# Recurrent products in one PSUM region, high half of the state first, and feed-forward work spread between half steps

## The diff under test

`ps_r`, `ps_z` and `ps_c` become one region of 4 x 64 columns. A product has 48 matmuls of 64 columns. First come all that need only the high half of the data, then a wait for the low half, then the 16 with the low half. VectorE adds the projection in one operation. The high half is written directly (not cast from the full value), ahead of the full value, and TensorE waits for it (`rh_hi`, `h_hi`) to start. All four `lo_xr` are VectorE's. The lists of ScalarE and VectorE are reordered.

```
-                        pe.matmul(ps_step[:, :, m], wt[w][:, 0, k, rows], data[:, :, k], start=k == 0, stop=False)
-                        mm = pe.matmul(ps_step[:, 0, m], wt[w][:, 1, k, rows], data[:, 0, k], start=False,
-                                       stop=k == KT - 1)
+            def step_product(ps_step, w, data, lo_ready, n, done):
+                def one(wp, dp, k, m, first=False, last=False):
+                    return pe.matmul(ps_step[:, m], wt[w][:, wp, k, m * P:(m + 1) * P], data[:, dp, k],
+                                     start=first, stop=last, skip_group_check=True)
+                for m in range(KT):
+                    for k in range(KT):
+                        one(0, 0, k, m, first=m == 0 and k == 0)
+                        one(1, 0, k, m)
+                pe.wait_ge(lo_ready, n)
+                for m in range(KT):
+                    for k in range(KT):
+                        mm = one(0, 1, k, m, last=k == KT - 1)
                 mm.then_inc(done, 1)
...
+            def reset_product(g, s):
+                pe.wait_ge(h_hi, products(g, s))
+                step_product(ps_r, "u_r", last_state(s), h_ready, products(g, s), r_acc)
...
+                pe.wait_ge(rh_hi, products(g, s))
+                step_product(ps_c, "u_h", rh_parts, rh_ready, products(g, s), c_acc)
...
-                dve.scalar_tensor_tensor(dst, ps_step[:, 1], unscale[:, i:i + 1], at_step(proj, s), ALU.mult, ALU.add)\
-                    .then_inc(part, 1)
-                dve.wait_ge(part, products(g, s))
-                dve.scalar_tensor_tensor(dst, ps_step[:, 0], unscale[:, i:i + 1], dst, ALU.mult, ALU.add)\
+                dve.scalar_tensor_tensor(dst, ps_step, unscale[:, i:i + 1], at_step(proj, s), ALU.mult, ALU.add)\
                     .then_inc(done, 1)
...
+            def reset_state(g, s):
+                n = products(g, s)
+                dve.wait_ge(r_sig, n)
+                dve.tensor_tensor(rh_parts[:, 0], rg, state, ALU.mult).then_inc(rh_hi, 1)
                 dve.tensor_tensor(rg, rg, state, ALU.mult).then_inc(rh_full, 1)
+                dve.wait_ge(rh_hi, n)
                 dve.wait_ge(rh_full, n)
-                dve.tensor_copy(rh_parts[:, 0], rg).then_inc(rh_hi, 1)
-                dve.wait_ge(rh_hi, n)
                 dve.tensor_tensor(rh_parts[:, 1], rg, rh_parts[:, 0], ALU.subtract).then_inc(rh_ready, 1)
...
+                dve.scalar_tensor_tensor(at_step(hist[:, 0], s), hc, STATE_SCALE, kept, ALU.mult, ALU.add).then_inc(h_hi, 1)
                 dve.scalar_tensor_tensor(state, hc, STATE_SCALE, kept, ALU.mult, ALU.add).then_inc(state_done, 1)
```

More of the change, by code:

```diff
@@ L554, in condition @@
                     for k in range(KT):
-                        mm = pe.matmul(ps_step[:, 0, m], w[:, k, m * P:(m + 1) * P], ys[:, k], start=k == 0,
+                        mm = pe.matmul(ps_step[:, m], w[:, k, m * P:(m + 1) * P], ys[:, k], start=k == 0,
                                        stop=k == KT - 1)
@@ L746, in window @@
                 hi_xk(q, 1)
+                prev_gate(q, 0)
                 prev_key(q, 2)
+                reset_gate(g, 2)
+                hi_xk(q, 2)
                 prev_key(q, 3)
-                hi_xk(q, 2)
-                reset_gate(g, 2)
+                update_gate(g, 2)
+                prev_gate(q, 1)
                 hi_xk(q, 3)
-                update_gate(g, 2)
+                hi_xr(q, 0)
+                tanh(g, 2)
+                prev_gate(q, 2)
+                hi_xr(q, 1)
+                prev_gate(q, 3)
+                reset_gate(g, 3)
+                hi_xr(q, 2)
+                update_gate(g, 3)
+                hi_xr(q, 3)
                 if first:
@@ L791, in window @@
                 tanh(g, 5)
+                reset_gate(g, 6)
                 if proj:
@@ L934, in window @@
                 keep(g, 1)
+                keep(g, 2)
+                keep(g, 3)
                 if first:
                     split_weight("gate")
[L937 to L940, removed]
                 for m in range(KT):
@@ L1173, in window @@
                 reset(g, 1)
+                update(g, 1)
                 lo_xk(q, 0)
-                update(g, 1)
                 take_cond(q, 1)
@@ L1181, in window @@
                 mix_key(q, 2)
+                reset_pre(g, 2)
                 take_cond(q, 3)
+                reset_state(g, 2)
+                update(g, 2)
                 mix_key(q, 3)
-                reset(g, 2)
                 lo_xk(q, 2)
-                update(g, 2)
+                mix_gate(q, 0)
                 lo_xk(q, 3)
-                mix_gate(q, 0)
+                candidate_pre(g, 2)
                 mix_gate(q, 1)
-                new_state(g, 2)
+                blend(g, 2)
                 lo_xr(q, 0)
+                mix_gate(q, 2)
                 lo_xr(q, 1)
-                mix_gate(q, 2)
+                reset_pre(g, 3)
                 mix_gate(q, 3)
-                reset(g, 3)
+                reset_state(g, 3)
                 update(g, 3)
+                lo_xr(q, 2)
+                lo_xr(q, 3)
                 new_state(g, 3)
@@ L1206, in window @@
                 take_value(q, 0)
+                reset_pre(g, 6)
                 take_value(q, 1)
+                reset_state(g, 6)
+                update(g, 6)
                 if proj:
                     lo_x(g + 1, 0)
-                reset(g, 6)
-                if proj:
                     lo_x(g + 1, 1)
-                update(g, 6)
+                candidate_pre(g, 6)
+                take_value(q, 2)
+                blend(g, 6)
                 if proj:
@@ L1216, in window @@
                     lo_x(g + 1, 3)
-                take_value(q, 2)
-                new_state(g, 6)
+                reset_pre(g, 7)
                 take_value(q, 3)
-                reset(g, 7)
+                reset_state(g, 7)
                 update(g, 7)
@@ L1241, in final @@
                     mix_gate(q, m)
-                    if m < 2:
-                        lo_xr(q, m)
+                    lo_xr(q, m)
                 for m in range(KT):
@@ L1280, in _ @@
             dve.wait_ge(zc_done, 1)
+            dve.tensor_scalar(at_step(hist[:, 0], 0), hc, STATE_SCALE, None, ALU.mult).then_inc(h_hi, 1)
             dve.tensor_scalar(state, hc, STATE_SCALE, None, ALU.mult).then_inc(state_done, 1)
-            split_state(0, 1)
+            state_low(0, 1)
             scale("u_r")
```

88 lines of the change are left out of this document (25 added, 63 removed).

## What the kernel has to compute

```
z = sigmoid(x_t @ W_z + h @ U_z + cond @ C_z + b_z)
r = sigmoid(x_t @ W_r + h @ U_r + cond @ C_r + b_r)
hh = tanh(x_t @ W + (r * h) @ U + cond @ C + b)
h = (1 - z) * h + z * hh                        # 128 steps, one after the other
x = x + cumsum(h_t @ W_attn.T + bias)           # over the 512 features
y = ((x * cond * s) @ weight) * d               # "cond" product, s a constant, d per output column
xk = mu_k * y + (1 - mu_k) * y_prev;  xr = mu_r * y + (1 - mu_r) * y_prev
x = x + sigmoid(xr @ W_r'.T) * (relu(xk @ W_k.T)**2 @ W_v.T)   # "gate", "key", "value"
```

## Where the time went without the edit

| | us |
|---|---|
| runs | 2216.47, 2220.19, 2232.82; median 2220.19 |
| profiled execution | 2220.89 |
| its span, first to last instruction | 2219.1 |
| TensorE busy (matmuls) | 2026.3, 91% |
| weight loads busy | 1647.4, 74% |
| VectorE busy | 1371.5, 62% |
| ScalarE busy | 569.0, 26% |
| POOL busy | 496.5, 22% |

### Its profile

One profiled execution on the slowest core, in us unless ns is written; L12 is line 12 of the kernel. 1 busy time (PEld: TensorE's weight loads), 2 busy tenths in 40 slices (PEclk: granted clock), 3 DMA queues, 4 the chain that ended last, 5 costly groups with the idle time before them and its releaser, 6 DMA issues.

```text
span 2219.1 us, 44471 instructions
## 1 busy us (share of the span) xinstructions
PE 2026.3 (91%) x18480; PEld 1647.4 (74%) x18480; DVE 1371.5 (62%) x2509; ACT 569.0 (26%) x1071; POOL 496.5 (22%) x481
## 2 busy tenths in 40 slices
PE   8859898999999999898999989999998999989988
PEld 7657777877777787777777777787767777777766
DVE  3776757566565755747566565765747566566663
ACT  2232313132131312313132131312313132131323
POOL 0130513204031130403204031230403204031222
PEclk9979999999999999999999999999999999999999
DMA  7220443514334252333514334252333514334341
GB/s 268 96 83 14 174 131 96 190 58 138 105 119 155 77 163 86 124 125 95 190 56 145 104 117 153 76 169 80 123 126 98 188 57 145 106 115 152 95 135 57
DMA packets 81686, 265.18 MB, mean 120 GB/s; under 512 B 9185, under 2 KB 9313, under 8 KB 78946
## 3 DMA queue, kind: packets, MB, share of 16 engines
q1 hardware_dynamic: 81506, 262.32, 36.6%
HBM read 232.93 MB, written 29.36 MB: 118 GB/s over the span
## 4 chain that ended last, share of the span: by engine, by line
PE 62%; DVE 28%; ACT 6%; issue 4%; DVEq 0%; DMA 0%; POOL 0%; SPq 0%; ACTq 0%
PE ps L347 15%; PE ps L349 15%; PE ps L348 15%; PE ps_r L356 4%; DVE raw L1082 4%; PE ps_c L356 3%; DVE work L987 3%; DVE work L984 3%; PE ps_z L356 3%; DVE work L1018 2%; DVE x_parts L1050 2%; PE ps_r L357 2%; DVE hist L1028 2%; DVE work L1021 2%; PE ps_c L357 2%
## 5 line engine op out<-in xcount | busy, mean ns | idle before, releaser
L927 POOL TENSOR_TENSOR work<-work 128x256 f32<-128x256 f32 x127 | 104.6, 824 | 1449.5 <-ACT work L639 1449.5
L347 PE MATMUL ps<-x_parts,home 128*128 128x512 f32 x1024 | 413.8, 404 | 10.3 <-DVE home L1147 5.3
L349 PE MATMUL ps<-x_parts,home 128*128 128x512 f32 x1024 | 402.1, 393 | 0.0
L348 PE MATMUL ps<-x_parts,home 128*128 128x512 f32 x1024 | 401.5, 392 | 0.0
L639 ACT ACTIVATE work<-work 128x256 f32<-128x256 f32 x254 | 105.9, 417 | 825.2 <-DVE work L987 825.1
L356 PE MATMUL ps_r<-hist,w_u_r 128*128 128x128 f16 x2032 | 202.6, 226 | 95.7 <-DVE hist L1028 91.5
L356 PEld LDWEIGHTS ps_r<-hist,w_u_r 128*128 128x128 f16 x2032 | 182.1, 101 | 141.2 <-DVE hist L1028 123.4
L356 PEld LDWEIGHTS ps_c<-rh_parts,w_u_h 128*128 128x128 f16 x2032 | 178.8, 100 | 80.2 <-DVE rh_parts L1002 51.4
L356 PE MATMUL ps_c<-rh_parts,w_u_h 128*128 128x128 f16 x2032 | 198.3, 224 | 43.8 <-DVE rh_parts L1002 41.0
L347 PEld LDWEIGHTS ps<-x_parts,home 128*128 128x128 f32 x1024 | 194.5, 190 | 49.8 <-issue 9.3
L349 PEld LDWEIGHTS ps<-x_parts,home 128*128 128x128 f32 x1024 | 193.9, 189 | 42.2
(11 more groups left out here) (127 smaller groups left out, 3783.3 us busy)
## 6 DMA issues: line engine op xcount, KB each, us to landing
home<-kept_cond SPq DMA_DIRECT2D x60, 512.0 KB, 4.1
home<-kept_key SPq DMA_DIRECT2D x60, 512.0 KB, 4.7
home<-kept_gate SPq DMA_DIRECT2D x60, 512.0 KB, 3.9
home<-kept_value SPq DMA_DIRECT2D x60, 512.0 KB, 3.9
home<-kept_w_r SPq DMA_DIRECT2D x56, 512.0 KB, 4.1
home<-kept_w_z SPq DMA_DIRECT2D x56, 512.0 KB, 3.9
raw<-x SPq DMA_DIRECT2D x64, 256.0 KB, 4.2
x<-x SPq DMA_DIRECT2D x64, 256.0 KB, 5.3
```

The source lines that it names most:

```text
L347: pe.matmul(ps_tile, w(0, k, m), data[:, 0, k], start=first, stop=False, **group)
L348: pe.matmul(ps_tile, w(0, k, m), data[:, 1, k], start=False, stop=False, **group)
L349: return pe.matmul(ps_tile, w(1, k, m), data[:, 0, k], start=False, stop=last, **group)
L927: pool.tensor_tensor(kept, zg, state, ALU.mult).then_inc(zh_done, 1)
```

## On the chip

Faster: a run takes 6.0% less time than it did.

The changed kernel takes 2089.4 us (median of 4 runs, 2080.2 to 2092.4) against 2219.7 us on the same chip: ratio 0.9396, 95% interval 0.9346 to 0.9445, so 6.0% faster. In a later comparison on one chip the same kernel came to 0.9376 (0.9348 to 0.9403). The profiled execution has a span of 2090.6 us, 128.5 less than before; 2105 us was forecast, within a range of 2070 to 2160.

What follows compares the result with a forecast made beforehand. TensorE was taken as busy 91% of the span, but late VectorE work set about a third of its end. Loop -93, setup -9, window 1 -5, last stretches -10, outside products +2: -115, giving 2105 us, range 2070 to 2160.

Steps and rivals of the forecast that it cites:

- Terms 1 to 3: Loop steps: 1.25 us less vector work, high half 1.25 us earlier, reordered queues; 97 of 103.5 us lost come back.
- the four places named: TensorE's waits in each loop window: candidate of step 2 (2.01 us), reset_update of steps 3, 4, 7 (1.92, 2.19, 1.29).
- The residual: Step 4 of each loop window: low half up to 1 us late, 0.5 us of wait left.
- Term 2: TensorE's product start: high half 1.25 us earlier; low half 0.9 us behind it, just covered by 0.93 us of matmuls.
- That sign: VectorE's busy time: a fall of about 150 us would show the forecast right.
- Term 4: Recurrent products of 48 matmuls: 29 ns each, +0.027 us a product, +10 us, 8 in the loop; upper bound 42.7 ns.
- rival C: All 381 products: weight load sets the spacing; at 42.7 ns +249 us, 2354 us, 6% slower; chance 0.11.
- Term 5: Loop's granted clock of 0.98: fewer waits give back 12 us, between 0 and 35.
- Term 6: TensorE's issue stops near each loop window's start: supply emptied sooner, 0.6 us a window more, +8 us (0 to 17).
- Rival B: Every reset and update pair in the loop: instruction supply runs dry, 1 us each, 2209 us, no change; chance 0.07.
- Rival A: Steps 3 to 6: VectorE and POOL keep setting the pace, low half 1 to 1.5 us late, 2148 us; chance 0.14.
- the swap that I named: Window 1: about 12 us of waits go, but POOL's half of gate weights (4.6 us) meets the gate products; -5 us.

## Afterwards

### Why the prediction came out as it did

| step | forecast, us | measured, us |
|---|---|---|
| waits of the loop | -97 | -100.1 (103.5 less 3.4 left) |
| clock | -12 | -24 (27 in 17 half-clock stretches before, 3.4 in 2 after) |
| products, loop | +8 | +12 (312 x 0.04) |
| instruction supply | +8 | 0 (17.3 before, 17.1 after) |
| not assigned | | +1 |
| **loop** | **-93** | **-110.8** |
| setup | -9 | -6.0 |
| window 1 | -5 | -3.2 |
| window 15 and the last feed-forward | -10 | -8.5 |
| products outside the loop | +2 | in the rows above |
| **sum** | **-115** | **-128.5** |

The time came out 16 us below the forecast and inside the range. The main mechanism was right; two terms of the sum, the clock and the instruction supply, were 20 us too cautious together, and the products and the ends took about 8 us of that back.

**Terms 1 to 3 held in the main:** the waits for VectorE went, and TensorE became the bound. Besides the four places named, about 10 of the 103.5 us stood in two more: before the reset product of step 2 in each window (0.38 us) and before the candidate product of step 3 in 8 of the 13 (0.64 us). The residual was put at the wrong place: half a microsecond at step 4, where there is none; 0.26 us at step 7, where I had seen none and where the high half takes 1.40 us beside POOL. Term 2 said that the mid-product wait is just covered; the run that waited for the low half first showed that this cover is worth 29 us or more in the loop. That the orders matter beside the shorter chain was right: with the new products alone 25 us of waits stay.

VectorE's busy time fell by 119 us, not 150. That sign left out the two `lo_xr` (23 us) and took 0.43 us for the operations that replace the casts. Their medians are 0.42 us, but some rows reach 1.4 us and more, like the one above beside POOL, and the means are 0.55 us (line 1004), 0.65 (line 1005) and 0.68 (line 983).

**Term 4** was 0.04 us a product where I took 0.027; its bound of 42.7 ns, and rival C with it, was refuted by the run with 48 matmuls alone. The Trainium skill ("TensorE: Matmul & The Clock Gate", section "Back-to-back issue gap") has about 81 ns a matmul for such a stream at 128 columns. The measurement decides: 29.2 ns at 64 columns with a load each, and 85.3 ns for a pair of 128 and 64 columns.

**Term 5 was mis-sized.** The granted clock of the loop rose from 0.98 to 1.00, and the half-clock stretches cost 24 us less, for 12 forecast and a bound of 35. The balance says the same: what is left of the loop's gain after waits and products is 110.8 - 100.1 + 12.5 = 23 us. The run with new orders alone had the same 1.00 while 81 us of waits stood, none longer than 1.87 us, so the clock came back before the waits were gone. No run changed the clock alone; that the waits of 1.9 us and more brought the stretches is read from where the 17 lie.

**Term 6 forecast a cost that did not come.** Stops by "issue" are 17.3 us before and 17.1 after, but 12.0 in the second profile of the same changed kernel: they vary by 5 us between executions and did not grow. Rival B fell, and with it the step that took a faster emptied supply for a longer stop. The Trainium skill ("Runtime: NRT & Kernel Launch", section "Instruction fetch mechanics") ties such a stall to a taken branch; in these traces the stops of the loop stand within the first 5 us of a window, at both rates of use, which agrees. No run here took the branch away.

**Rival A** is what the runs with two adds and with the late start show in part: 2.8 to 4.0 us a window of waits when what TensorE waits for comes 0.5 to 0.9 us later.

**Setup and the ends** gave 17.7 of 24 us. In window 1 the swap that I named took place: TensorE now stops for 3.2 us before the `gate` products, until POOL's half of the weights ends, and moving that half to VectorE took 2.6 to 4.4 us off the window. What of setup's shortfall is chance stays open; its length was 165.8 and 163.9 us in two executions of the changed kernel.

### What to carry to other kernels

Before costing a change on the busiest engine, ask which engine ends its waits: here a vector chain that is 1.25 us shorter per half step removed some 80 of 103 us of TensorE's waits, and a better order of VectorE's work all but 3 of the rest, for 16 more matmuls a product that cost 0.04 us. Splitting a product so that its first two thirds need only what is ready first is a cheap cover for the last vector operations: in the three places where TensorE arrived just on time it was worth about their 0.87 us each. And when waits go, look for the clock: a term of its own, here about a fifth of the gain.

### What the runs showed of the hardware

- fp16 matmuls of 64 columns, each with a new 128 x 128 weight load, start 29.2 ns apart (48 in 1.40 us) at the full clock.
- Two VectorE operations in a row without a wait between them start closer together than the first one's row lasts. In the changed kernel, in order of time:

```profile
348.34 0.43 DVE L1004 SCALAR_TENSOR_TENSOR hist<-work 128x256 f16<-128x256 f32 x1
348.68 0.42 DVE L1005 SCALAR_TENSOR_TENSOR work<-work 128x256 f32<-128x256 f32 x1
349.20 0.42 DVE L1011 TENSOR_TENSOR hist<-work,hist 128x256 f16<-128x256 f32 x1
```

  0.34 us from line 1004 to 1005, which do not depend on each other, and 0.52 us to line 1011, which waits for 1005. So writing the high half with an operation of its own costs 0.34 us of VectorE's time, and the cast with its wait 0.33 (1020.88 to 1021.21). The two cost VectorE the same; the high half is 0.33 us later with the cast, which TensorE feels at step 7 alone.
- VectorE's operation of line 1004 (128 x 256 elements) takes 0.43 us, but 1.40 beside POOL's addition of line 908, at one place in each of the 13 windows.
